# Both B transposes of an octet in one slot, x activated first, the next input's statistics in other slots, slot 4's jobs ahead of its exponent

**Trace summary.** How to read it: one execution, slowest core, us unless ns; L and a number is a source line. 1 busy time by engine, 2 the same in 40 slices (tenths; PEclk the granted TensorE clock), 3 DMA queues, 4 the chain that set the end, 5 groups by cost and what they waited for, 6 DMA issues and landing times. The chain is left out here.

```text
span 1306.3 us, 26508 instructions
## 1 busy us (share of the span) xinstructions
PE 1148.9 (88%) x10328; PEld 894.4 (68%) x10328; DVE 1036.1 (79%) x1927; ACT 781.5 (60%) x1158; POOL 482.6 (37%) x553
## 2 busy tenths in 40 slices
PE   2789989989998999899989998999899739999995
PEld 2566767666766676667766675767676538999995
DVE  6878889888898889888978997899798643676563
ACT  3477567666666666666667756765676604554452
POOL 2032223613261326033513431342236323567766
PEclk9899999999999999999999999999999858999998
DMA  7000000000010001000100010010000202112211
GB/s 231 8 2 3 18 9 18 20 16 9 18 34 4 6 19 34 7 3 19 34 10 1 18 35 9 1 36 17 9 19 18 98 8 67 49 49 82 65 33 49
DMA packets 33708, 38.65 MB, mean 30 GB/s; under 512 B 2709, under 2 KB 32181, under 8 KB 33073
## 3 DMA queue, kind: packets, MB, share of 16 engines
q1 hardware_dynamic: 33152, 35.92, 8.8%
q0 software_dynamic: 432, 1.05, 0.5%
HBM read 28.83 MB, written 9.18 MB: 29 GB/s over the span
## 5 line engine op out<-in xcount | busy, mean ns | idle before, releaser
L1196 DVE SCALAR_TENSOR_TENSOR bc<-p_proj,cw,bc 128x510 f32<-128x510 f32 (+2 forms) x768 | 560.0, 739 | 127.8 <-ACT bc L796 121.6
L964 POOL TENSOR_SCALAR_AFFINE_SELECT decay<-decay 128x512 f32<-128x512 f32 x256 | 162.3, 635 | 604.8 <-ACT decay L834 604.7
L796 ACT ACTIVATE bc<-p_proj,cb,cw 128x512 f32<-128x512 f32 x256 | 198.5, 775 | 250.9 <-PE p_proj L490 250.4
L490 PE MATMUL p_proj<-xh_hi,w_hi 128*128 128x512 f32 x544 | 243.3, 447 | 32.0 <-DVE bc L1196 21.1
L490 PE MATMUL p_proj<-xh_hi,w_lo 128*128 128x512 f32 x544 | 217.4, 400 | 0.0
L490 PE MATMUL p_proj<-xh_lo,w_hi 128*128 128x512 f32 x544 | 216.9, 399 | 0.0
L834 ACT ACTIVATE decay<-p_d 128x512 f32<-128x512 f32 x256 | 151.9, 593 | 68.8 <-PE p_d L580 68.5
L1202 DVE TENSOR_TENSOR decay<-p_g,decay 128x512 f32<-128x512 f32 x256 | 174.0, 680 | 8.5 <-PE p_g L594 8.5
L594 PE MATMUL p_g<-bc 64*128 64x128 f32 x2048 | 152.2, 286 | 16.8 <-DVE decay L1202 16.5
L594 PEld LDWEIGHTS p_g<-bc 64*128 64x128 f32 x2048 | 128.5, 189 | 52.3 <-issue 48.6
L490 PEld LDWEIGHTS p_proj<-xh_hi,w_hi 128*128 128x128 f32 x544 | 103.9, 191 | 79.6 <-DVE bc L1196 32.7
(11 more groups left out here) (161 smaller groups left out, 1987.5 us busy)
## 6 DMA issues: line engine op xcount, KB each, us to landing
x_in<-u SPq DMA_DIRECT2D x9, 512.0 KB, 3.9
bc<-w_tiles SPq DMA_DIRECT2D x4, 1088.0 KB, 11.4
z_raw<-u SPq DMA_DIRECT2D x8, 512.0 KB, 4.1
x_dram<-u_norm SPq DMA_DIRECT2D x8, 512.0 KB, 3.0
x_in<-x_dram SPq DMA_DIRECT2D x8, 512.0 KB, 4.0
x_res<-x_dram SPq DMA_DIRECT2D x8, 512.0 KB, 4.6
out<-y SPq DMA_DIRECT2D x8, 512.0 KB, 3.0
d_mov<-cs_dram SPq DMA_DIRECT2D x64, 12.0 KB
```

The lines of the kernel that those rows point to most:

```text
L490: r = nc.tensor.matmul(out, x, y, start=(k == 0 and m == 0), stop=(last and m == 2))
L796: nc.scalar.activation(dst, p_proj[m % 2][:], ACT.Identity, bias=cb[:, m:m + 1], scale=cw[:, m, TAPS - 1:TAPS]).then_inc(s_tap3, 1)
L964: pool.affine_select(out=v, in_=v, compare_op=ALU.is_ge, fill=0.0, base=0, pattern=[[0, NBC], [1, P]], channel_multiplier=-1).then_inc(s_m ...
L1196: nc.vector.scalar_tensor_tensor(out=d3[:, :, shift:], in0=src[:, :, :SEQ - shift], scalar=cw[:, m, w:w + 1], in1=d3[:, :, shift:], op0=AL ...
```

**Old kernel.**

- median of three runs (range): 1309.08 us (1306.95 to 1309.32)
- profiled execution: 1308.07 us
- its span: 1306.3 us
- busy PE / weight load / DVE / ACT / POOL: 1148.9 / 894.4 / 1036.1 / 781.5 / 482.6 us
- mean granted clock of TensorE: 0.968

**Reference program.**

```python
proj = einsum('bld,ed->ble', layernorm(x), W_in)
xBC, z, A_log = split(proj, [CONV_DIM, CONV_DIM + D_INNER])   # x 256, B and C 32 heads x 64 each
A_log = -softplus(A_log)
xBC = silu(conv_b + sum(xp[:, w:w + L] * conv_w[:, w] for w in range(4)))
...
L = exp(_segsum(A))                                          # decays inside a chunk of 128 tokens
Y_diag = einsum('bclhn,bcshn,bhcls,bcshp->bclhp', C, B, L, X)
states = einsum('bclhn,bhcl,bclhp->bchpn', B, decay_states, X)
...
Y_off = einsum('bclhn,bchpn,bhcl->bclhp', C, states, exp(A_cumsum))
y = (Y_diag + Y_off) + D * X
yg = y * silu(z);  yn = yg * rsqrt(mean(yg * yg) + 1e-5) * rms_w
return yn @ W_out.T
```

**Patch.** Four things move; no instruction is added or removed. Both B transposes of an octet are issued in the slot that had the second one, and their copies by ScalarE likewise one slot later. In slot 9 x is activated before the first SiLUs of the octet, not behind them. The statistics of the next input go from slots 24 and 25 to 7 and 11, their variance from 26 to 23. In slot 4 the last decay exponent of the slot is issued behind the chunk states and the cumulative sums.

```diff
@@ slot_jobs
-        if v in (0, 1):
-            jobs.append(f"BT{q}{v}{tag}")
+        if v == 1:
+            jobs += [f"BT{q}0{tag}", f"BT{q}1{tag}"]
@@ TensorE, heads_and_octets
-                for head in late_heads(n, i):
+                for head in late_heads(n, i) if n != 4 else []:
                     decay_exponents(*head)
...
-                if v in (0, 1):
-                    b_transposes(ii, q, v, i, tag)
+                if v == 1:
+                    for h in range(2):
+                        b_transposes(ii, q, h, i, tag)
@@ TensorE, one_pass (and likewise behind the last pass)
                     if n == 4:
                         cumsums(i)
+                        for head in late_heads(n, i):
+                            decay_exponents(*head)
@@ ScalarE, take_octet
-                if v in (0, 1):
-                    copy_out(b_tok[:, v], take(f"BT{q}{v}{tag}", i)[:])
+                if v == 1:
+                    for h in range(2):
+                        copy_out(b_tok[:, h], take(f"BT{q}{h}{tag}", i)[:])
@@ ScalarE, one_pass
+                        if n == QT + 1:
+                            silu_x(i)
                         if n > QT or not first:
                             silu_pairs(i if n > QT else i - 1, q, h)
-                        if n == QT + 1:
-                            silu_x(i)
@@ VectorE, one_pass
-                    if n in (24, 25):
-                        norm_stats(i + 1, (0, 1) if n == 24 else (2, 3))
-                    if n == 26:
+                    if n in (7, 11):
+                        norm_stats(i + 1, (0, 1) if n == 7 else (2, 3))
+                    if n == 23:
                         norm_variance(i + 1)
```

More of the change, by code:

```diff
@@ L761, in _ @@
                 heads_and_octets(n, PAIRS)
+                for head in late_heads(n, PAIRS) if n == 4 else []:
+                    decay_exponents(*head)
             y_half_transposes(PAIRS - 1, 1, PAIRS, "-")
```

**Predicted.** TensorE bounds the eight passes, but a ScalarE, VectorE and TensorE chain sets the pace around the SiLU slots. Terms +0.5 + 0 - 0.35 + 0.2 = +0.35 us a pass, nearly 3 us overall: 1309.1 to 1311.5 us, range 1304 to 1317.

**Effect.** About level: a run takes 0.25% more time than it did.

The changed kernel takes 1311.66 us (median of 12 runs, 1309.83 to 1312.69) against 1308.27 us before (12 runs); the ratio is 1.0025, with a 95% interval of 1.0016 to 1.0034. It is slower by 0.25%. The profiled execution took 1311.71 us, its span is 1310.0 us, the mean granted clock 0.965. The busy times say nothing: PE 1151.6 us (1148.9 before), DVE 1037.8 (1036.1), ACT 781.6 (781.5).

A forecast was written before the change was run, and what follows sets the result against it.

The forecast's parts named there:

- first octet: Scores already start on the mix; the first B transposes, moved behind that gate, cost about 0.5 us a pass.
- x first: Activating x before the SiLUs only makes its transposes ready earlier, ahead of the same gate; no time of its own.
- third octet: Statistics moved from before the taps: scores 0.85 us earlier, minus 0.5 for the job, a gain of 0.35 a pass.
- second octet: Second octet of each pass: put at zero.
- Slot 4: Exponent exposed behind the cumulative sums, two copies of B now before the chunk states: about 0.2 us lost a pass.
- strongest way to the other side: Gate gives way in most octets; some 30 octets each give back a 0.37 us wait: about 1299 us.

**Why the prediction was right.**

The forecast was 1311.5 us, slower; measured were 1311.66 against 1308.27 before. The main cause of the loss is that both transposes of B of an octet now stand behind the scores of their slot. Those scores have to wait for a chain of ScalarE and VectorE (SiLUs, newest tap, mix). In the slot before, the first transposes filled time in which TensorE would have waited for this chain anyway; behind the scores TensorE runs without a break and they cost the 0.43 us that they add to it. With this one part done alone, the kernel took 1315.09 us (ratio 1.0061) and lost 0.42 us a pass in the first octet and 0.44 in the third. With the first transposes left in their new slot but issued ahead of the scores, the changed kernel took 1303.42 us, and the loss of the first octet was 0.00 us. With this part undone in the changed kernel, it took 1307.73 us, level with the kernel before (1.0005); that gain lies in the third octet, since the first one then lost 0.36 us to another part, x first.

Point by point:

- The first octet was to lose 0.5 us a pass, as its scores start on the mix already and the job goes behind them: right in mechanism, and 0.43 us in size. Counted from a fixed job of TensorE in slot 7, these scores start at 12.70 us before and after the change.
- The third octet was to gain 0.35 us: the statistics held its taps, without them the scores come 0.85 us forward, and the job takes 0.5 back. It gained 0.33 us. With the statistics moved alone the octet gained 0.76 us and the kernel took 1301.29 us; with the transposes moved alone it lost 0.44. The two make 0.32; both terms were a little too large.
- The second octet was put at zero, without a reason. It lost 0.03 us a pass: its scores came 0.34 us forward, and the job behind them took that back.
- The fourth octet had no term. Its job behind the scores costs the same, but the chunk states in slot 4 wait longer than that for ScalarE's copy of B and start at the same place, 30.7 us behind the transposes of x in slot 30, in all seven kernels that were profiled.
- x first was only to make its transposes ready earlier: true in the changed kernel, but not in itself. With the transposes apart and x first, the first octet lost 0.36 us, because the first transposes then held TensorE for 1.82 us ahead of the projection.
- Slot 4 was to lose 0.2 us a pass, because the exponent leaves a wait in which it was nearly hidden and two copies of B precede the states: the step that was off, in size and in mechanism. The copies cost nothing, as the states start where they did. From slot 30 to slot 7 of the next pass the changed kernel lost 0.38 us a pass in the profile, and between -0.01 and 0.61 in single passes. In the only pair of passes where the clock fell in neither kernel, it lost nothing: the exponent is exposed in slot 4 (the next projection starts 1.30 us behind the start of the cumulative sums instead of 0.96), and the projection of slot 6, which waits for VectorE's taps, gives it back. VectorE splits the cumulative sums first, and the taps behind the split start 4.51 us behind the sums in both kernels. The timeline of TensorE of the kernel before, in that pass:

```profile
920.00 1.04 PE L531 MATMUL p_t<-mats_sb,sp 128*32 128x128 f32 x8
920.96 0.50 PE L490 MATMUL p_proj<-xh_hi,w_hi 128*128 128x512 f32 x1
...
925.29 0.50 PE L490 MATMUL p_proj<-xh_hi,w_hi 128*128 128x512 f32 x1 [0.63 <-DVE bc L1196]
```

and of the changed kernel:

```profile
924.78 1.04 PE L531 MATMUL p_t<-mats_sb,sp 128*32 128x128 f32 x8
925.75 0.40 PE L580 MATMUL p_d<-d_mov,d_stat 46*128 46x128 bf16 x4
926.08 0.50 PE L490 MATMUL p_proj<-xh_hi,w_hi 128*128 128x512 f32 x1
...
930.07 0.50 PE L490 MATMUL p_proj<-xh_hi,w_hi 128*128 128x512 f32 x1 [0.29 <-DVE bc L1202]
```

The wait falls from 0.63 to 0.29 us, by as much as the projection before it was late, and both projections start 5.29 us behind the cumulative sums. What slot 4 did cost came with falls of TensorE's granted clock, of which the forecast said nothing: six in the changed kernel at about 0.6 us each against three before at about 0.3 make 2.7 us, and the loss there was 2.69 (the prices are read from single passes in the last section). With the exponent put back, the kernel took 1309.13 us and lost 0.09 us a pass there.

The strongest way to the other side, that the scores come forward because ScalarE and VectorE run earlier, did not happen in the first and the fourth octet, nor in the third when the transposes alone were moved (its scores start 12.49 us behind a fixed job in slot 23, as before).

That 1311.5 and 1311.66 lie so close is partly luck. The terms add up to 0.35 us a pass and so to 2.8 us, which gives 1311.9 from 1309.1, not 1311.5. That start, the median of three runs, was 0.8 us above the median of 12 beside the changed kernel, and the measured change is 3.4 us. Between the first and the last of the fixed jobs the changed kernel lost 4.41 us in its trace, with slot 4 at nearly double its term; the parts ahead of and behind them, for which the forecast had no term and which vary from execution to execution, took back 0.7 (+0.78 and -1.49). What held is the sign and the two main terms, the first octet and the third.

**What to carry to other kernels.**

Here a job that filled an engine's wait was free (0.00 us), and the same job behind the point where that wait ends cost what it added there (0.43 us), unless a later wait took it up, as in slot 4. So before moving a job, find which wait ends last in its old place and in its new one, and compare the two starts, not the waits that the job itself shows. The own wait of the first transposes (0.35 to 0.91 us in most of their places) looked like the thing to save, but taking it away only moved the wait to the next instruction that hung on the same chain. Parts of a change should be timed apart: here one part was worth -0.46% and another +0.61%, and together they largely hid each other.

**What the runs showed of the hardware.**

TensorE's granted clock fell in slot 4 of some passes and not of others, after waits of the same length. The windows of 1 us of the changed kernel (us from the span's start: length, busy share of PE, PEld, DVE, ACT and POOL, granted clock of TensorE, DMA share, GB/s), around a wait that ended at 546.28:

```profile
545.00:546.00 1.00, 0.00 (x0) 0.00 (x0) 1.00 (x3) 1.00 (x3) 0.65 (x1) 1.00 0.00 0
546.00:547.00 1.00, 0.72 (x19) 0.75 (x20) 0.30 (x2) 0.80 (x2) 0.00 (x0) 1.00 0.00 0
547.00:548.00 1.00, 1.00 (x7) 0.69 (x5) 1.00 (x2) 0.00 (x0) 0.00 (x0) 0.56 0.00 0
548.00:549.00 1.00, 1.00 (x7) 0.64 (x6) 1.00 (x3) 0.19 (x1) 0.00 (x0) 0.50 0.00 0
549.00:550.00 1.00, 1.00 (x3) 0.81 (x3) 0.97 (x2) 0.68 (x2) 0.43 (x1) 0.50 0.08 16
...
924.00:925.00 1.00, 0.65 (x18) 0.68 (x19) 0.30 (x2) 0.87 (x2) 0.04 (x1) 1.00 0.00 0
925.00:926.00 1.00, 1.00 (x12) 0.77 (x10) 1.00 (x2) 0.00 (x0) 0.00 (x0) 1.00 0.00 0
```

The clock goes from 1.00 (2.4 GHz) to 0.50 (1.2 GHz) when TensorE is already at work again, after an idle time of 2.31 us; three passes later the same wait of 2.31 us, ended at 924.35, brings no fall. The Trainium skill, in "TensorE: Matmul & The Clock Gate" (What's actually happening), says that the gate knows only half and full rate; the trace agrees, since the windows in a fall read 0.50 and those outside 1.00 (0.56 is the window in which it changed).

A fall has a price that depends on the order in slot 4. Set against the kernel before, all 42 stretches from slot 30 to 7 of the six profiles fit one rule to about 0.1 us: with the old order a fall costs 0.3 us (the kernel with the transposes together alone, which had none, gained 0.25 to 0.33 us in the three passes where the kernel before had one, and was level, to 0.02 us, in the other four); with the exponent behind the cumulative sums it costs 0.6 us (0.55 to 0.66 in the passes where only that kernel had one); without a fall both orders cost the same, to 0.03 us. The number of falls was 3, 5, 5 and 0 of seven in the profiles with the old order and 6, 5 and 5 with the new. Whether the new order makes falls more frequent, these few profiles do not settle. The profile without any fall there fits its other runs: their mean granted clock was 0.971 to 0.976 over the execution, against 0.965 to 0.970 in the kernel before on the same chip. Why that kernel has fewer falls is open.
